# Node numbering and product order in a two-layer graph attention kernel

## The edit

Sources get the numbering of destinations, (src mod 125, src div 125). So the neighbour products take the same runs of 125 columns of xT as the self products, the rows of the last sums come out in tile order, the output is written in tile order (runs of 512 bytes instead of 2 KB), and the features are read where they are, without the way through DRAM. In `nodes` the order becomes scores, self, neighbour products, on TensorE, VectorE and ScalarE. In the edge preparation the remainder, the last of three steps on VectorE, is now what ScalarE copies for the first array, and the quotient enters the second. A path for inputs that the fast path can't take is renumbered too; it does not run here.

```diff
@@ sync @@
-                    sp.wait_ge(new_x, L * T // JT)
-                    sp.dma_start(x1_table.rearrange(tiles, p=P), xs[:]).then_inc(x1_out, 16)
-                    sp.wait_ge(x1_out, 16)
-                    sp.dma_start(tmp, x1_table.rearrange(hl, t=T)).then_inc(x1_in, 16)
...
-                sp.dma_start(out.rearrange(hl, t=T)[:, t.start:t.stop, :], so[:, t.start:t.stop, :]).then_inc(out_ok, 16)
+                sp.dma_start(out.rearrange(tiles, p=P)[:, t.start:t.stop, :], so[:, t.start:t.stop, :]).then_inc(out_ok, 16)
@@ tensor, nodes @@
+                done = (NBU + BANKFULS) * l
                 for u in range(U_ALL):
-                    if u >= 7:
-
-                        pe.wait_ge(nb_sb, (NBU + BANKFULS) * l + u - 6)
-                    if u < NBU:
-                        for r in range(3 * u, min(T, 3 * u + 3)):
-                            last = pe.matmul(ps[0:P, u % 7, (r % 3) * NW:(r % 3 + 1) * NW], xT[:, r::T], wideN[:, l, :], start=True, stop=True)
-                        last.then_inc(nb_ps, 1)
-                    elif u < NBU + BANKFULS:
-                        for t in span(u - NBU):
+                    if u >= 2 * BANKFULS:
+
+                        pe.wait_ge(nb_sb, done + u - 2 * BANKFULS + 1)
+                    elif u >= BANKFULS:
+                        pe.wait_ge(a_sb, BANKFULS * l + u - BANKFULS + 1)
+                    if u < BANKFULS:
+                        n = len(span(u)) * P
+                        pe.matmul(ps[0:P, u, 0:n], wa1_rep[:, l, :], xT[:, u * PER_BANK * P:u * PER_BANK * P + n],
+                                  start=True, stop=True).then_inc(a_ps, 1)
+                    elif u < 2 * BANKFULS:
+                        for t in span(u - BANKFULS):
...
                     else:
-                        q = u - NBU - BANKFULS
-                        n = len(span(q)) * P
-                        pe.matmul(ps[0:P, u % 7, 0:n], wa1_rep[:, l, :], xT[:, q * PER_BANK * P:q * PER_BANK * P + n],
-                                  start=True, stop=True).then_inc(a_ps, 1)
+                        v = u - 2 * BANKFULS
+                        for r in range(3 * v, min(T, 3 * v + 3)):
+                            last = pe.matmul(ps[0:P, u % 7, (r % 3) * NW:(r % 3 + 1) * NW], xT[:, r * P:(r + 1) * P], wideN[:, l, :], start=True, stop=True)
+                        last.then_inc(nb_ps, 1)
@@ scalar @@
-            act.wait_ge(hi_ok, 1)
-            nc.scalar.copy(e_16[0], e_f[1]).then_inc(prep_ok[0], 1)
+            act.wait_ge(row_ok, 1)
+            nc.scalar.copy(e_16[0], e_f[0]).then_inc(prep_ok[0], 1)
@@ vector, nodes: so is evicted before NB @@
+                for q in range(BANKFULS):
+                    t = span(q)
+                    dve.wait_ge(nb_ps, done + q + 1)
+                    nc.vector.tensor_tensor(so[:, t.start:t.stop, :], ps[0:P, q, 0:len(t) * D].rearrange("p (t d) -> p t d", d=D),
+                                            biasS[:, l, :].unsqueeze(1).to_broadcast([P, len(t), D]), ALU.add).then_inc(nb_sb, 1)
                 for u in range(NBU):
...
-                for q in range(BANKFULS):
-                    u, t = NBU + q, span(q)
...
@@ vector, edge preparation @@
-            link(nc.vector.tensor_scalar(f1, f0, -(T - 1) / 2, 1.0 / T, ALU.add, ALU.mult))
-            nc.vector.tensor_scalar(f1, f1, ROUND, -ROUND, ALU.add, ALU.add).then_inc(hi_ok, 1)
-            dve.wait_ge(hi_ok, 1)
-            link(nc.vector.scalar_tensor_tensor(f0, f1, -float(T), f0, ALU.mult, ALU.add))
+            link(nc.vector.tensor_scalar(f1, f0, -(P - 1) / 2, 1.0 / P, ALU.add, ALU.mult))
+            link(nc.vector.tensor_scalar(f1, f1, ROUND, -ROUND, ALU.add, ALU.add))
+            nc.vector.scalar_tensor_tensor(f0, f1, -float(P), f0, ALU.mult, ALU.add).then_inc(row_ok, 1)
...
-            nc.vector.scalar_tensor_tensor(e_16[1], f2, float(T), f0, ALU.mult, ALU.add).then_inc(prep_ok[1], 1)
+            nc.vector.scalar_tensor_tensor(e_16[1], f2, float(T), f1, ALU.mult, ALU.add).then_inc(prep_ok[1], 1)
@@ vector, end @@
-            dve.wait_ge(x1_in, 16)
+            dve.wait_ge(new_x, L * T // JT)
...
-                    link(nc.vector.scalar_tensor_tensor(y, y, 0.0, tmp[:, t.start:t.stop, :], ALU.max, ALU.add))
+                    link(nc.vector.scalar_tensor_tensor(y, y, 0.0, xs[:, t.start:t.stop, :], ALU.max, ALU.add))
```

More of the change, by code:

```diff
@@ L111, in gnn_kernel @@
         KW = nb[:, 0:3 * KEYS * GP].bitcast(BF16).rearrange("q (s g j k i) -> q s g j k i", s=2, j=3, k=KEYS, i=2)
-        tmp = ab[:].rearrange("p (t d) -> p t d", d=D)
         HI = hot[:, :, 0:HV * GP].rearrange("q s (g v i) -> q s g v i", v=HV, i=2)
@@ L146, in gnn_kernel @@
         wgt = cut(P, K)
-        src_hl = cut(P, 2 * K).rearrange("p (j k) -> p j k", j=2)
+        src_tl = cut(P, 2 * K).rearrange("p (j k) -> p j k", j=2)
         dst_tl = cut(P, 2 * K).rearrange("p (j k) -> p j k", j=2)
@@ L179, in gnn_kernel @@
         a_table = nc.dram_tensor("a_table", [N, 1], F32).ap()
-        x1_table = nc.dram_tensor("x1_table", [N, D], F32).ap()
         blocks = nc.dram_tensor("edge_blocks", [LASTB + 1, 3 * SLOTS], I32).ap()
@@ L205, in gnn_kernel @@
         as_float = sem("edges_as_floats")
-        hi_ok = sem("sources_n_over_T_ready")
+        row_ok = sem("sources_modulo_P_ready")
         delta_ok = sem("target_distances_ready")
@@ L238, in gnn_kernel @@
         x0_in = sem("input_reloaded")
-        x1_out = sem("x1_written")
-        x1_in = sem("x1_loaded")
         g_in = sem("general_edges_loaded")
@@ L263, in gnn_kernel @@
         tiles = "(t p) d -> p t d"
-        hl = "(p t) d -> p t d"
         LOADS = 16 * (9 * L + 2)
@@ L409, in general_loads @@
                 sp.wait_ge(nb_sb, (NBU + BANKFULS) * (l + 1))
-                sp.dma_start(node_table.rearrange(hl, t=T), NB).then_inc(tab, 16)
+                sp.dma_start(node_table.rearrange(tiles, p=P), NB).then_inc(tab, 16)
                 sp.wait_ge(a_sb, BANKFULS * (l + 1))
@@ L866, in nodes @@
                     act.wait_ge(a_ps, l * BANKFULS + q + 1)
-                    nc.scalar.activation(ab[:, q * PER_BANK * P:q * PER_BANK * P + n], ps[0:P, (q + NBU + BANKFULS) % 7, 0:n], ACT.Identity,
+                    nc.scalar.activation(ab[:, q * PER_BANK * P:q * PER_BANK * P + n], ps[0:P, q, 0:n], ACT.Identity,
                                          bias=ba_b[:, l:l + 1]).then_inc(a_sb, 1)
@@ L1104, in general_sums @@
                 dve.wait_ge(g_in, 48)
-                for ids, parts, m in ((src_i, src_hl, T), (dst_i, dst_tl, P)):
+                for ids, parts in ((src_i, src_tl), (dst_i, dst_tl)):
                     link(nc.vector.tensor_copy(parts[:, 1, :], ids))
-                    link(nc.vector.tensor_scalar(parts[:, 0, :], parts[:, 1, :], -(m - 1) / 2, 1.0 / m, ALU.add, ALU.mult))
+                    link(nc.vector.tensor_scalar(parts[:, 0, :], parts[:, 1, :], -(P - 1) / 2, 1.0 / P, ALU.add, ALU.mult))
                     link(nc.vector.tensor_scalar(parts[:, 0, :], parts[:, 0, :], ROUND, -ROUND, ALU.add, ALU.add))
-                    link(nc.vector.scalar_tensor_tensor(parts[:, 1, :], parts[:, 0, :], -float(m), parts[:, 1, :], ALU.mult, ALU.add))
+                    link(nc.vector.scalar_tensor_tensor(parts[:, 1, :], parts[:, 0, :], -float(P), parts[:, 1, :], ALU.mult, ALU.add))
             dve.sem_inc(g_msg[l], 1)
             g_i = src_i if l < L else dst_i
-            row, blk = (dst_tl[:, 1, :], dst_tl[:, 0, :]) if l < L else (src_hl[:, 0, :], src_hl[:, 1, :])
+            to = dst_tl if l < L else src_tl
+            row, blk = to[:, 1, :], to[:, 0, :]
             with dve.Fori(0, K) as k:
@@ L1195, in nodes @@
                     return
+                done = l * (NBU + BANKFULS)
+                for q in range(BANKFULS):
[3 more added lines that the diff above has]
+                                            biasS[:, l, :].unsqueeze(1).to_broadcast([P, len(t), D]), ALU.add).then_inc(nb_sb, 1)
                 for u in range(NBU):
                     n = min(3, T - 3 * u)
-                    dve.wait_ge(nb_ps, l * (NBU + BANKFULS) + u + 1)
+                    dve.wait_ge(nb_ps, done + BANKFULS + u + 1)
                     nc.vector.tensor_tensor(NB[:, 3 * u:3 * u + n, :], ps[0:P, u % 7, 0:n * NW].rearrange("p (t d) -> p t d", d=NW),
                                             biasN[:, l, :].unsqueeze(1).to_broadcast([P, n, NW]), ALU.add).then_inc(nb_sb, 1)
-                for q in range(BANKFULS):
-                    u, t = NBU + q, span(q)
-                    dve.wait_ge(nb_ps, l * (NBU + BANKFULS) + u + 1)
-                    nc.vector.tensor_tensor(so[:, t.start:t.stop, :], ps[0:P, u % 7, 0:len(t) * D].rearrange("p (t d) -> p t d", d=D),
-                                            biasS[:, l, :].unsqueeze(1).to_broadcast([P, len(t), D]), ALU.add).then_inc(nb_sb, 1)
             nodes(0)
```

## What the kernel has to compute

```python
def attention(x, row, col):                 # row = src, col = dst
    x_in = x
    for l in range(2):
        out_self = x @ Ws[l] + bs[l]
        neigh = x[row] @ Wn[l] + bn[l]
        score = sigmoid(x[col] @ Wa[l, :D] + neigh @ Wa[l, D:] + ba[l])[:, None]
        agg = segment_sum(neigh * score, col, N)
        ssum = segment_sum(score, col, N)
        x = ln(gelu(out_self + agg / (ssum + 1e-6)) + x) * gamma[l] + beta[l]
    return x

x = ln(x + attention(x, src, dst))
h = x @ kernel1
out = segment_sum(edge_weight[:, None] * h[dst], src, N)
x = ln(x + relu(out + bias1))
```

## The kernel as it stood

| what | us |
|---|---|
| median of the timed runs | 1126.35 |
| the profiled execution: its time | 1124.01 |
| its span in the trace | 1122.2 |
| PE busy / DVE busy / ACT busy | 850.8 / 888.5 / 537.1 |
| first layer: neighbour products start | 54.24 |
| first layer: last score product ends | 76.88 |
| edge preparation: first cast on ACT starts | 77.53 |
| first one-hot of the edges on DVE starts | 101.96 |
| second layer: neighbour products start | 436.15 |
| second layer: first product of the attention loop starts | 462.63 |
| last stage: features written to DRAM, reload issued | 686.80, 703.67 |
| first output transfer issued | 1099.35 |

### Its profile

The page is one execution under the profiler, slowest core; times in us unless marked ns, Lnnn a source line. Parts: engine busy times, 40 slices in busy tenths (PEclk is TensorE's granted clock), DMA queues, the critical chain, the costliest instruction groups (busy, mean ns, idle before and its releaser), DMA issues.

```text
span 1122.2 us, 27742 instructions
## 1 busy us (share of the span) xinstructions
PE 850.8 (76%) x10371; PEld 726.6 (65%) x10371; DVE 888.5 (79%) x1226; ACT 537.1 (48%) x898; POOL 166.5 (15%) x108
## 2 busy tenths in 40 slices
PE   6473477767776877888778774599989898989990
PEld 3463477766676777787667663477767676767760
DVE  5147999999999865466676674999989898989947
ACT  0135576656556551556546541255545454545530
POOL 2141000131303130003353432000000000000002
PEclk9585599889889898999999996699999999999995
DMA  6320000000000001000000001100000000000001
GB/s 201 92 77 1 0 1 2 1 1 1 1 1 1 1 0 58 1 0 1 0 1 0 0 2 53 64 2 3 2 2 2 3 2 2 2 3 2 2 2 58
DMA packets 24872, 18.15 MB, mean 16 GB/s; under 512 B 2302, under 2 KB 23254, under 8 KB 24649
## 3 DMA queue, kind: packets, MB, share of 16 engines
q1 hardware_dynamic: 16838, 11.60, 3.3%
q0 software_dynamic: 2080, 2.51, 0.9%
q10 hardware_dynamic: 5856, 2.64, 0.8%
HBM read 13.53 MB, written 8.00 MB: 19 GB/s over the span
## 4 chain that ended last, share of the span: by engine, by line
PE 29%; DVE 17%; issue 9%; ACT 2%; DVEq 1%; POOL 1%; ACTq 0%; POOLq 0%
PE ps L575 11%; PE ps L615 9%; DVE nb L1067 6%; PE ps L594 6%; PE ps L603 3%; DVE score_bufs L1041 1%; DVE hot L1062 1%; DVE nb L1041 1%; DVE stats L927 1%; DVE hot L1064 1%; PE ps L695 1%; DVE mv L930 1%; DVE so L937 0%; ACT L784 0%; POOL rstd L458 0%
## 5 line engine op out<-in xcount | busy, mean ns | idle before, releaser
L784 ACT ACTIVATE score_bufs<-ab,nb 125x625 f32<-125x625 f32 x250 | 199.0, 817 | 197.7 <-DVE nb L1041 101.0
L575 PE MATMUL ps<-nb,score_bufs 125*125 (+1 forms) x1260 | 183.2, 297 | 29.7 <-DVE score_bufs L1041 28.8
L575 PE MATMUL ps<-nb 125*125 (+1 forms) x1240 | 178.3, 295 | 28.6 <-DVE nb L1041 26.6
L575 PEld LDWEIGHTS ps<-nb,score_bufs 125*125 125x125 f32 x1260 | 165.3, 206 | 36.9 <-issue 29.4
L575 PEld LDWEIGHTS ps<-nb 125*125 125x125 f32 x1240 | 161.1, 204 | 37.5 <-issue 36.9
L594 PE MATMUL ps<-nb,hot 128*128 128x50 bf16 x4725 | 146.1, 189 | 39.1 <-DVE nb L1067 23.3
L594 PEld LDWEIGHTS ps<-nb,hot 128*128 128x128 bf16 x4725 | 141.1, 99 | 50.3 <-issue 24.6
L1041 DVE TENSOR_TENSOR score_bufs<-score_bufs,arena 125x625 f32<-125x625 f32 x126 | 119.4, 947 | 52.3 <-PE ps L575 29.6
L1041 DVE TENSOR_TENSOR nb<-score_bufs,arena 125x625 f32<-125x625 f32 x124 | 116.6, 940 | 46.2 <-PE ps L575 26.0
L803 ACT COPY arena<-ps 125x450 f32<-125x450 f32 x189 | 97.1, 514 | 114.9 <-PE ps L594 109.5
L615 PE MATMUL ps<-arena,hcur 125*128 125x500 f32 (+1 forms) x350 | 146.2, 545 | 0.2 <-ACT arena L810 0.2
(11 more groups left out here) (111 smaller groups left out, 710.4 us busy)
## 6 DMA issues: line engine op xcount, KB each, us to landing
xs<-in_x_dram ACTq DMA_DIRECT2D x1, 1562.5 KB
hot<-in_x_dram SPq DMA_DIRECT2D x1, 1562.5 KB
x_table<-xs SPq DMA_DIRECT2D x1, 1562.5 KB
ab<-x_table SPq DMA_DIRECT2D x1, 1562.5 KB
edge_blocks<-in_src_dram SPq DMA_DIRECT2D x1, 1561.0 KB
edge_blocks<-in_dst_dram SPq DMA_DIRECT2D x1, 1561.0 KB
edge_blocks<-in_edge_weight_dram SPq DMA_DIRECT2D x1, 1561.0 KB
out_dram<-so SPq DMA_DIRECT2D x6, 250.0 KB
```

Of the source, the lines that this page charges most:

```text
L575: last = pe.matmul(ps[0:P, 2 * (j % 2) + k // 3, (k % 3) * (D + 1):(k % 3 + 1) * (D + 1)], PR[slot][:, k * P:(k + 1) * P], nb_row(r, 0, D ...
L784: nc.scalar.activation(S[slot], ab[:, j * JC:(j + 1) * JC], ACT.Sigmoid, bias=nb_row(r, B, B + 1)).then_inc(B_s[l], 1)
```

## Forecast, written ahead of the run

TensorE was taken to bound the node products opening each attention layer. The sum was 1126.35 - 3.7 (first layer) - 4.0 (second layer) = 1118.6 us, range 1115.5 to 1122.0.

## On the chip

New time over old: 0.9952, so close to no change.

The kernel after takes 1120.17 us (median of 5 runs, 1118.58 to 1120.72) against 1126.03 us for the kernel before in the same comparison (5 runs, 1124.84 to 1126.64). The ratio is 0.9952, with a 95% interval of 0.9936 to 0.9968: 5.4 us less by the ratio, 5.9 by the medians. The profiled execution took 1120.72 us, with a span of 1118.8 us.

A forecast was written before the change was run, and what follows sets the result against it.

The forecast's parts named there:

- The strided read hid the slow clock: Node products of both layers: contiguous products in front run at half speed, losing about 3.1 and 1.6 us, perhaps 2.2.
- The first layer is bounded by the gathered edges: First layer's products: ScalarE's cast also needs the gathered edges, so it comes at about 73.8 instead of 77.53; 3.7 us gained.
- The second layer's stage: Second layer's products: the table load opening the loop waits for the last eviction, now VectorE's; it comes 4.0 us earlier.
- The output's 512-byte runs: Output write: packets shrink from 2 KB to 512 bytes, same rate as reloads; priced at nothing, up to 1 us risk.
- The reload through DRAM is off the path: Features' round trip to DRAM: its removal was given no gain, being off the path.
- The loops "keep their instructions": Attention and scatter loops, which fill most of the span: instructions kept, no change of time in the sum.

## Looking back

### Why the prediction was right, and which term it lacked

The forecast was 1118.6 us, 7.7 us less than the kernel before, with a range from 1115.5 to 1122.0; the time is 1120.17 us.

The main cause of the gain is the contiguous stationary operand of the neighbour products. With runs of 125 columns instead of every 25th they took 5.71 us per layer instead of 11.94, and that one token in the kernel before brought it to 1121.82 us (ratio 0.9962). With the strided read put back alone, and all the rest of the change kept, the ratio was 0.9998.

The total came out within 1.6 us of the forecast in part by luck: the two layers' stages gave 1.4 to 1.6 us more than was forecast, and two terms that were put at nothing, the second loop and the output, took 1.6 to 3.2 us.

**The strided read hid the slow clock: right.** The forecast said that contiguous products would pay for the half clock in which the strided ones lost nothing, 3.1 us in the first layer and 1.6 to 2.2 in the second. The scores, now first, took 8.57 and 7.08 us instead of 5.41: 3.2 and 1.7 us.

**The first layer is bounded by the gathered edges: right.** It named a gain of 3.7 us with the cast at 73.8 us; the first cast of the edges came at 73.03 (73.53 in a second trace), 4.0 to 4.2 us sooner after the first product, and ScalarE waited for the transfer. The new order, given a part in this, had none: with the old order and the contiguous read the cast came as early. What ScalarE gained by being free early was idle time, 9.82 us of it.

**The second layer's stage: right in kind, 1.1 us too small.** 4.0 us were forecast, 5.1 measured (26.48 to 21.34 us). TensorE's part fell by 4.6 us, since the slow clock cost the scores 1.7 us and not the 2.2 that the sum used, and the way from its last product to the loop's first fell by another 0.56, 3.83 to 3.27 us, which the sum left out.

**The output's 512-byte runs: priced at nothing, 0.6 us.** The argument was that reloads of that grain ran at the same rate. The tail from the last VectorE instruction to the end of the span is 5.07 to 5.22 us with 512 bytes and 4.45 to 4.56 with 2 KB, also where the output alone was put back to 2 KB. The output's packets of 512 bytes took 31.2 ns each on average, those that load the input features again ahead of the second layer 27.0.

**The reload through DRAM is off the path: held by the traces.** The kernel before with the contiguous read alone still has it, and the stages around it are as long as without it.

**The loops "keep their instructions", so their time was put at no change: the step that failed.** The second attention loop, five groups of five tiles, grew from 206.02 and 207.67 us to 208.62 and 208.66 in two traces of each. No instruction of it changed, and the rest of the change is not needed: with the contiguous read alone in the kernel before, it took 208.75 us. When the loop starts has a part in it: with the stage ahead of it stretched back to 26.39 us by useless products and all else as after the change, it took 207.76 us (one trace), and each of its groups matched the second trace of before within 0.05 us. What differs is the granted clock: groups behind the first that kept the full clock took 40.6 to 41.9 us, those that lost it for a while 42.6 to 45.5. But a late start is not enough: with the strided read put back alone the stage took 27.47 us and the loop still 208.37. Which starts keep the clock stays open, and so does why the loop of before came out at 206.02 once and at 207.67 the other time.

Gains of 4.1 and 5.1 us, less 1 to 2.6 in that loop and 0.6 at the output, leave 6.0 to 7.6 us; the medians differ by 5.9, the ratio by 5.4 with an interval from 3.6 to 7.2. The first loop and the scatter stage vary by 1.2 to 2.5 us between two executions of the same program, so a finer account is not to be had from these traces.

### What to carry to other kernels

Give the stationary operand of a matmul contiguous columns, by numbering the data so if need be; the cost of a stride shows as a weight load that does not speed up with the clock. Before counting a shorter stage, look at what ended last beside it (here a gather, which capped the first layer's gain) and at the granted clock at its start, which long, badly paced work can hide. A loop in which TensorE waits regularly can give back a microsecond or two when only its start moves (0.9 and 2.1 us here), so compare the stage that was changed, and let several traces or the timed runs judge the total.

### What the runs showed of the hardware

**A stride in the stationary operand.** 50 instructions of 130 columns took 11.94 us with a stride of 25 f32 values and 5.71 us without, 0.239 and 0.114 us each. The strided pace was the same at both levels of the clock: in the kernel before the strided weight loads took 0.33 us each and started 0.23 us apart, at a granted clock of 0.50 and of 1.00 alike. Contiguous loads follow the clock: those of the scores after the change took 0.33 us each at 0.50 and 0.19 at 1.00. The Trainium skill, page "SBUF — State Buffer", section "Door 1: The DMA port swizzle", says that SBUF is read in lines of 16 bytes and that each access that crosses to a new line pays. The trace agrees in kind: here each value lies 100 bytes from the last.

**VectorE beside GpSimd.** VectorE's f32 steps over 125x1664 values took 5.03 and 4.99 us beside GpSimd's subtractions of 4.11 and 3.34 us, and 1.88 to 1.89 us when they started with GpSimd idle. Not every step is held: a reduction over as many values took 1.89 us beside a subtraction of 3.77 us. Two subtractions moved from GpSimd to VectorE shortened the preparation by 4.4 us, although VectorE is the busier engine.

**Code placement.** 79 matmuls that nothing reads, placed in an idle stretch 600 us ahead, made the scatter loop 11 us longer (405.18 against 392.17 to 394.62 us): TensorE waited 8 instead of 4 times for its issue in 300 us, 2 to 3.7 us each. The Trainium skill, page "Runtime: NRT & Kernel Launch", section "Instruction fetch mechanics", says that instructions are fetched in blocks and that the cost of a boundary is mostly hidden. That a fetch is what these waits are is not shown by a run here; that they are not hidden is.

**Useless work to hold the clock.** 22 matmuls ahead of the second loop held its first ten instructions at 1.36 instead of 2.51 us. The loop lost the clock later and took 209.43 us all the same. Where 2.63 us of idle time followed the useless work, the products behind it were as slow as without it (7.07 against 7.08 us).
